# A fused decoder layer: extra TensorE matmuls of the identity ahead of waits

**Profiler page.** The page is one execution under the profiler, slowest core; times in us unless marked ns, Lnnn a source line. Parts: engine busy times, 40 slices in busy tenths (PEclk is TensorE's granted clock), DMA queues, the critical chain, the costliest instruction groups (busy, mean ns, idle before and its releaser), DMA issues.

```text
span 1075.2 us, 20507 instructions
## 1 busy us (share of the span) xinstructions
PE 1009.9 (94%) x6893; PEld 913.5 (85%) x6893; DVE 867.3 (81%) x2166; ACT 598.1 (56%) x1590; POOL 369.3 (34%) x307
## 2 busy tenths in 40 slices
PE   5899999999999999999999798999999799899985
PEld 4799999999999999999998557888887488677664
DVE  5999999999999999989999887888887573333267
ACT  4566666666666666666665465456664532333334
POOL 3343333332433333334322523332331266133400
PEclk9999999999999999999999979999999899999987
DMA  9800000000100000000000001000000512233234
GB/s 341 303 24 17 5 28 11 20 21 2 30 11 12 21 11 21 21 2 1 2 2 1 26 23 38 1 1 1 1 1 6 189 65 96 81 106 110 79 112 133
DMA packets 27465, 53.07 MB, mean 49 GB/s; under 512 B 4971, under 2 KB 15851, under 8 KB 26923
## 3 DMA queue, kind: packets, MB, share of 16 engines
q1 hardware_dynamic: 23235, 42.00, 12.2%
q0 software_dynamic: 3408, 9.34, 2.5%
q10 hardware_dynamic: 720, 0.42, 0.1%
HBM read 40.31 MB, written 16.59 MB: 53 GB/s over the span
## 4 chain that ended last, share of the span: by engine, by line
PE 76%; DVE 10%; issue 6%; ACT 4%; POOL 1%; DMA 1%; SPq 0%; ACTq 0%; POOLq 0%; DVEq 0%
PE bank L1463 12%; PE bank L1465 12%; PE bank L1464 12%; PE bank L1649 5%; PE bank L1539 5%; PE bank L1491 4%; PE bank L1810 4%; PE bank L1528 3%; PE bank L1828 3%; PE bank L1626 3%; PE bank L1540 2%; PE bank L1490 2%; PE bank L1623 2%; PE bank L1782 2%; DVE y L1399 1%
## 5 line engine op out<-in xcount | busy, mean ns | idle before, releaser
L659 POOL TENSOR_TENSOR qkr<-rcos,rsin 128x512 f32<-128x512 f32 x128 | 165.2, 1291 | 285.1 <-DVE rsin L1058 199.4
L798 ACT ACTIVATE qkb<-bank,bqk 128x256 f32<-128x256 f32 x256 | 107.4, 471 | 168.6 <-PE bank L1465 168.6
L1463 PE MATMUL bank<-xh,wqkh 128*128 128x256 f32 x512 | 168.5, 329 | 12.1 <-POOL wqkl L631 12.1
L1465 PE MATMUL bank<-xl,wqkh 128*128 128x256 f32 x512 | 144.7, 283 | 0.0
L1464 PE MATMUL bank<-xh,wqkl 128*128 128x256 f32 x512 | 144.6, 282 | 0.0
L1463 PEld LDWEIGHTS bank<-xh,wqkh 128*128 128x128 f32 x512 | 97.7, 191 | 15.5 <-issue 9.1
L1464 PEld LDWEIGHTS bank<-xh,wqkl 128*128 128x128 f32 x512 | 97.7, 191 | 3.2
L1465 PEld LDWEIGHTS bank<-xl,wqkh 128*128 128x128 f32 x512 | 97.6, 191 | 0.0
L1056 DVE TENSOR_TENSOR rcos<-qkb,cosT 128x512 f32<-128x512 f32 x128 | 88.5, 692 | 4.0 <-ACT qkb L798 2.5
L1058 DVE TENSOR_TENSOR rsin<-qkb,sinT 64x512 f32<-64x512 f32 x128 | 88.6, 692 | 1.8
L1057 DVE TENSOR_TENSOR rsin<-qkb,sinT 64x512 f32<-64x512 f32 x128 | 87.9, 686 | 1.7
(11 more groups left out here) (250 smaller groups left out, 2988.8 us busy)
## 6 DMA issues: line engine op xcount, KB each, us to landing
slots_x<-in_blank SPq DMA_DIRECT2D x1, 5031.0 KB, 26.4
xg<-slots_x SPq DMA_DIRECT2D x39, 129.0 KB, 2.1
qkraw<-in_wqk SPq DMA_DIRECT2D x16, 256.0 KB, 3.2
back<-token_o SPq DMA_DIRECT2D x16, 256.0 KB, 2.9
weg<-in_weg SPq DMA_DIRECT2D x1, 2816.0 KB
xraw<-in_xT SPq DMA_DIRECT2D x4, 512.0 KB, 7.6
vraw<-in_wv SPq DMA_DIRECT2D x8, 256.0 KB, 2.6
oraw<-in_wo SPq DMA_DIRECT2D x8, 256.0 KB, 2.7
```

The source lines that it names most:

```text
L659: pool.tensor_tensor(qkr[:, k % 2, :, :], rcos[:, k % 2, :, :], rsin[:, k % 2, :, :], ALU.add).then_inc(rope_done, 1)
L798: ins = act.activation(qkb[:, k % 2, j, :], bQK[k % 2][:, j * T:(j + 1) * T], ACT.Identity, bias=bqk[:, bass.ds(col, 1)])
L1463: pe.matmul(dst, lh, rh, start=first, stop=False)
L1465: return pe.matmul(dst, lh, rl, start=False, stop=last)
```

**Starting point.**

| | before |
|---|---|
| time, median of 3 (lowest to highest), us | 1080.7 (1076.71 to 1082.11) |
| profiled execution, time / span, us | 1077.07 / 1075.2 |
| PE busy | 1009.9 us, 94% |
| DVE busy | 867.3 us, 81% |
| mean granted TensorE clock | 0.972 |
| share of PE in the chain that ended last | 76% |
| share of DVE in it | 10% |

**Reference program.**

```python
x = _layernorm(x + _L0_attn_ref(x, W_Q, b_Q, W_K, b_K, W_V, b_V, W_O, b_O))
x = _layernorm(x + _L0_xattn_ref(x, ctx_2048, itok, W_kvc, W_dq, W_uq, W_qr, W_uk, W_kr, W_uv, W_o))
x = _layernorm(x + _L0_ffn_ref(x, router_w, w_gate, w_up, w_down, sw_gate, sw_up, sw_down, shared_gate_w))
```

**Change tried.** Two helpers issue matmuls whose results nothing reads: `fill` multiplies the 128x128 f32 identity by itself into 128 columns of a PSUM bank, `early_fill` multiplies a loaded weight by 256 columns of x. They are called at eleven places of TensorE's program, mostly in front of a wait; at the first scores and at the first norm they stand behind one. No other engine's program is changed.

```diff
+            def fill(dst, count):
+                for _ in range(count):
+                    pe.matmul(dst[:, 0:P], ident[:, :], ident[:, :], start=True, stop=True)
+            def early_fill(count):
+                for _ in range(count):
+                    pe.matmul(bank[7][:, 0:T], wqkh[0][0][:, 0, 0:P], xh[:, 0, 0:T], start=True, stop=True)
...
                 k = s + SC
+                if early and s == -7:
+                    early_fill(13)
+                if early and s == -5:
+                    early_fill(16)
...
                 if h == 1:
+                    fill(bank[4], 10)
                     pe.wait_ge(ml_done, 1)
+                if h >= 6 and h % 2 == 0:
+                    fill(bank[4], 4)
...
                     pe.wait_ge(rb_done, b + 1)
+                    if b == 0 and j == 0 and half == 0:
+                        fill(bank[7], 10)
...
             def first_norm(g):
+                if g == 0:
+                    pe.wait_ge(at_lo, 4)
+                    fill(bank[4], 10)
...
             def first_latent():
+                fill(bank[4], 14)
                 pe.wait_ge(wdql_done, 1)
...
             def logits(g):
+                if g == 1:
+                    fill(bank[4], 20)
                 pe.wait_ge(xtl_done, B + 2 * g + 2)
...
+                    if s == SPLIT + 2:
+                        fill(bank[4], 16)
                     pe.wait_ge(hl_done, s + 1)
...
                     j = s + 1
+                    if s >= TILES - 2:
+                        fill(bank[1], 6)
                     if 0 <= j < TILES:
```

**After the run.** The kernel now needs 0.64% less time.

Over 18 executions each, the median went from 1083.61 us (1076.71 to 1090.11) to 1074.85 us (1071.09 to 1078.2). The ratio is 0.9936, 95% interval 0.9915 to 0.9957: the change makes the kernel faster by about 0.6%. The ratio is taken over fast executions; the quotient of the two medians is 0.9919, a gain of 8.8 us or 0.8%. The scatter shrank as well, from 13.4 to 7.1 us between the fastest and the slowest execution. Both profiled executions lie low among their own: 1077.07 us before and 1071.09 us after.

What follows compares the result with a forecast made beforehand. TensorE carries most of the chain, losing time to idling and half clock. Gains of 3.5, 1.4, 1.8, 0.7 and 0.3 make 7.7 us, less about 1 for late fills: net 6.7, 1080.7 to 1074 us, 8 in 10 between 1068 and 1081.

Steps and rivals of the forecast that it cites:

- Logits: Around the second logits: 12 passes save 0.2 us each, 2.4, and the transposes between them about 1.1, together 3.5 us.
- First scores: At the first scores: three groups of score products save about 0.46 us each, 1.4 us.
- Start: At the kernel's start: 0.7 us from slow matmuls after the second split-weights wait; VectorE and loads limit what follows.
- Experts' end: At the routed experts' end: 0.3 us gained; what follows goes through stores and VectorE.
- Prologue: Cross-attention prologue: slow stretches would give back 4 us, but VectorE, busy 18.8 of 20 us, limits; 1.8 us counted.
- The price of a fill: All identity fills: about 0.11 us each, double at half clock; 20 take 2.2 us and fit the logits' 4.0 us wait.
- The 1 us that was taken off for fills that end late: Over the whole kernel: about 1 us lost to fills ending after the awaited work, leaving net 6.7 of 7.7 us.
- Slower by fills that fail to hold the clock: Whole kernel: clock falls anyway, some 5 us of half-clock fills delay real work, about 1084 us; chance of slower 0.07.

**Why the prediction came out right, and which of its terms did not.**

**What made the kernel faster.** The change puts unread matmuls, called fills here, at ten places of TensorE's program. Before the change TensorE idled for 1 to 4 us in several places, its clock was then granted at 1.2 instead of 2.4 GHz, and the work behind each wait ran at half speed. The fills take the place of the idle time and the clock stays at 2.4 GHz: the mean granted clock rose from 0.972 to 0.994. About half of the gain is in the prologue of cross-attention: with the fills of that prologue alone the median fell from 1083.39 to 1078.59 us, and with the whole change to 1073.98 on the same chip. The other half comes from the fills elsewhere: with all but the prologue's, on another chip, the median fell from 1082.53 to 1078.3 us. (That ratio, 0.9943 with a 95% interval of 0.9907 to 0.9979, overlaps the whole change's 0.9936, 0.9915 to 0.9957; the prologue's share rests on the kernel that has its fills alone.) The traces show the other half in part: at the second logits (2.6 us, of which 2.3 were lost again behind them in four of five traces), at the first scores (1.2) and at the start (about 1). Together that is some 2.6 of 4.2 to 4.6 us; where the rest comes from is not shown. That it is the idle time that counts was shown by moving the logits' 20 fills behind their wait: the clock fell as before, and the stretch became 4.5 us longer (one execution, read in its trace).

**The total.** 1074 us was forecast, from 1080.7; 1074.85 was measured, within the range of 1068 to 1081. The mechanism was right, idle time that costs the clock and fills that keep it. That the time came out within 1 us is luck: the kernel before turned out at 1083.61 us and not 1080.7, the gain by medians is 8.8 us and not 6.7, and the terms below miss on both sides.

**Logits: 3.5 us forecast, 2.6 measured.** A pass of the logits (one matmul of 512 columns) fell from 0.43 to 0.23 us as reckoned. The shortfall has two parts that the runs show: the fills end a little late (with half as many the gain was 2.9), and with faster passes TensorE soon waits again: 0.48 us for VectorE ahead of the third group of passes and 0.24 for ScalarE behind it, where it had not waited before, and 1.29 instead of 1.14 us for VectorE ahead of the fourth. In four of five traces of kernels whose fills held the clock through the logits, one of the whole change among them, the clock fell just behind the logits and took 2.3 us back, so what stays there is mostly 0.3 us. That was not considered.

**First scores: 1.4 us forecast, 1.2 measured.** Right, with one condition not foreseen: in the trace without the prologue's fills the clock was already at half when the scores' fills ran, they took 3.5 us instead of 2.4, and the gain was 0.1.

**Start: 0.7 us forecast, 0.65 measured in the first pair of traces.** Over seven traces it is more: four kernels with the start's fills lead the profile before by 0.45 to 0.68 us there, three without them are 0.42 to 1.25 us behind it. **Experts' end: 0.3 forecast, nothing shown.** The first pair of traces has 0.74, but the stretch varies by 2 us over the traces, and three kernels without these fills (-0.99 to +0.23) do no worse than four with them (-0.74 to +1.05). The 12 fills take 2.7 us in the chain there.

**Prologue: 1.8 forecast; this step failed.** The forecast priced two short stretches at half clock, from the one profile, and let VectorE, busy 18.8 of 20 us, take over as the limit. In the profiles of the kernel before and of the changed one the gain was nil (the prologue took 0.1 us longer): its 54 fills are 12 us of TensorE's time there and stand in the chain. But the profile that was priced lies low among the times of its kernel, 1077 us where the median is 1083.6. With the program of the kernel before unchanged up to the logits, two more traces (logits' fills alone, ahead of their wait and behind it) have the clock at half in the prologue for 20.5 and 47.8 us, where that profile has 17.1, and lost 3.4 and 9.4 us against it; the trace of the change without the prologue's fills has 44.4 us and lost 9.4. Across executions the prologue's fills are worth 4.8 us. What was missed is that a loss through the clock differs from one execution to the next, and a single profile shows one draw of it. The Trainium skill says on the page "TensorE: Matmul & The Clock Gate", section "Part 1: The HAM clock gate", that the number of slow matmuls differs between runs of the same kernel; it speaks of the start of a kernel. The traces here agree, in the middle of one, with 17.1 to 47.8 us at half clock in the same code.

**The price of a fill: 0.11 us forecast; this was wrong by two.** It was read from a row of eight matmuls in 0.89 us, which are four products in the program: an f32 product that is not a transpose is recorded as two matmuls. A fill costs 0.223 us. So the 20 fills of the logits do not fit well into 4.0 us, they take 4.47. The 1 us that was taken off for fills that end late cannot be read off as one number: at the logits it is 0.3 us, and in the prologue 12 us of fills stand in the chain in place of waits and slow work of nearly the same length. The Trainium skill, page "FP8 and Floating Point Precision", section "TensorE Precision Notes", says that true FP32 takes four passes through the array; 0.223 us at 2.4 GHz are 535 cycles for 128 columns, 4.2 a column, so the trace agrees. Fills of the length that was forecast were tried by halving their number: the median was 1076.16 us (1072.61 to 1086.64), no better than with all of them, and in the traced execution the prologue fell to half clock from 630 to 654 us all the same. So the dearer fill seems to be part of why the change worked there; that rests on one trace and on four of ten executions above 1081 us, where the whole change had none in 24.

**Slower by fills that fail to hold the clock, 1084 us.** Not seen with the fills in place; with those of the logits behind the wait, the mechanism showed itself: 20 fills took 7.54 us, and the kernel lost 4.5 us there.

**Open.** In both traces of the whole change self-attention runs ahead steadily, by 0.8 us between 60 and 585 us in code that was not touched (in the second one the drain behind it then loses 1.5), and in none of the other five changed kernels; no run explains it. What decides whether the clock comes back early in the prologue is open as well. Where the prologue's clock falls and comes back in each of the untraced executions is inferred from their times, not seen.

**What to carry to other kernels.**

When an engine's clock depends on what it did before, idle time costs twice: once as the wait, and once as slow work behind it. Unread matmuls ahead of the wait buy the second part back as long as they end about when the awaited work does; moved behind that wait, 20 of them took 7.54 us and gave back 3.1. And where the work behind gets faster, look for the next wait: at the logits the faster passes ran into one, and most of the gain was lost there. Take several executions before pricing such a stretch: where the profiled time lies in the scatter tells whether the profile shows a good or a bad draw.

**What the hardware showed that had not been expected.**

A busy TensorE did not always get its clock back: without the prologue's fills it worked with no gap from 624 to 656 us (16.00 of 16.00 us in either half) and was granted 0.50 throughout; so it was in the trace with the logits' fills behind their wait, whose program is that of the kernel before up to the logits. In the profile before, the clock was back after 6.8 us, at 621.7 us, near the start of the same loop over the heads, and fell again at 635.3. In three traces it came back only behind that loop: the loop's last product ends at 646.8, 649.4 and 650.2 us with half counts, without the prologue's fills and with the logits' fills behind their wait, and the clock is back at 653.7, 656.3 and 660.9. No run shows what decides. Windows of the kernel without the prologue's fills, of the one with the logits' fills behind their wait, and of the kernel before (columns as in the windows above; the clock is the third number from the end):

```profile
624.00:640.00 16.00, 16.00 (x44) 9.11 (x44) 12.05 (x23) 9.03 (x16) 0.00 (x0) 0.50 0.00 0
640.00:656.00 16.00, 16.00 (x47) 10.34 (x47) 11.04 (x18) 10.41 (x20) 3.78 (x3) 0.50 0.22 68
...
624.00:640.00 16.00, 16.00 (x44) 8.79 (x43) 12.05 (x24) 9.09 (x16) 0.00 (x0) 0.50 0.00 0
640.00:656.00 16.00, 16.00 (x47) 10.17 (x45) 11.05 (x19) 10.74 (x21) 3.49 (x3) 0.50 0.17 53
...
628.00:632.00 4.00, 3.79 (x20) 2.21 (x18) 4.00 (x9) 3.84 (x8) 0.00 (x0) 1.00 0.00 0
```

In 19 executions of the kernel before, on one chip, the time follows the mean granted clock: the four at 1077.4 to 1079.65 us have 0.968 to 0.970, the six above 1085 have 0.953 to 0.959. On average these six have 0.956 and 1086.3 us, those four 0.969 and 1078.2: a mean lower by some 0.014 is about 30 us more at half clock (0.014 x 2 x 1080), and goes with 8 us.
